# Order and cut of the opening loads in a two-layer decoder on one core

## The chip, the core and the metric

The kernel runs on one NeuronCore of a Trainium2 chip. The metric is the device time of one execution in microseconds, and the median of several runs is compared. The core has TensorE (PE, matrix products), VectorE (DVE), ScalarE (ACT), GpSimd (POOL) and SyncE (SP), each with its own queue of instructions, which it works off in order. They meet through semaphores. Transfers are issued from the queues of SyncE, ScalarE and GpSimd and are carried out by 16 DMA engines.

## The reference

Eight items of 256 tokens with 128 channels pass two layers. Every stage is added to its input and normalised:

```
x = ln(x + L0_attn(x))        # 16 heads of 64, causal
x = ln(x + L0_xattn(x, ctx))  # 16 heads of 8: causal self attention + attention to ctx
x = ln(x + L0_ffn(x))         # routing to 64 slots, a GRU step, slots attend to each other
x = ln(x + L1_attn(x))        # 16 heads of 64, causal, with rotary positions
x = ln(x + L1_xattn(x, ctx))  # 16 heads of 8 over ctx
x = ln(x + L1_ffn(x))         # 8 experts, top 2, capacity 512
```

The change touches how the first of these stages gets its operands. For layer 0 it is, for each item,

```
q, k, v = x @ wq.T, x @ wk.T, x @ wv.T      # 128 -> 1024 each, 16 heads of 64
p = softmax(causal(q @ k.T / 8)); out = concat(p @ v) @ wo.T
```

All of it is float32.

## The kernel before, in words

The work of the 64-wide attention is cut into *pairs*: two of the 16 heads of one item, whose queries, keys and values are 128 columns of the weights `a0_wq`, `a0_wk`, `a0_wv` (each 128 x 1024 float32, 512 KB). An item of one layer has 8 pairs, and `ATT` lists the order in which items and layers follow each other: item 0, 1, 2, 3 of layer 0, then item 0 of layer 1, and so on. Pair p passes these steps: `proj` (queries and keys, L1678), `v` (values, L1688), `score` (mask and scores, L1662, L1705, L1708), the maximum on VectorE (L1274, L1275), the exponentials on ScalarE (L1089), the reciprocal of the sums on VectorE (L1280), normalising on GpSimd (L963), two `turn` steps (transposes, L1717, with copies by VectorE at L1287 and by ScalarE at L1098), `vals` (L1728), and after eight pairs the output projection (L1742). In between run the pieces of the 8-wide attention, the slot routing, and at the end the experts.

The order on each engine is fixed when the kernel is built. `plan()` lists every step with its engine, an assumed length, the steps that it needs, a due time, and for some a time before which it may not begin (`opens`). `Plan.run` plays this through, and each engine takes the step with the earliest due time among those that are ready. Only the resulting order is used: the steps then wait for semaphores and for nothing else.

In the opening, SyncE issues the loads of `a0_wq` and `a0_wk` (semaphore `s_first`), then item 0's turned x, `xT`, and its rows, `xb` (one semaphore, `s_in[0]`), then `a0_wv` (`s_values`), the weights of the first layer's rest (SOON, L788), two contexts (L804), the weights of slot routing and of the second layer (REST, L835), and then the steps of its plan, of which the first two are the loads of items 1 and 2 (L781, L782). Turned x is what the projections read. The rows are read by VectorE when the output of the attention is added to them (L1308), after the output projection. ScalarE's queue loads the slot weights at the same time.

GpSimd makes the constants, waits for `s_first` at L900, and then does the steps of its plan. The first are `scale`, one for each pair of item 0, in which 128 columns of `a0_wq` are multiplied by 1/8 (L906); in the step with c = 0 there is another wait for `s_first` (L905). TensorE waits for `s_in[0]`, `s_first` and for scaling p before projection p. Among GpSimd's other steps are the fills, the last two of which write blanks of 2 MB each to the buffers `slots_d` (L935) and `sums_d` (L938) in HBM. VectorE has two memsets of ones in `hostS` (L1605) and the small steps from which the slot terms `crz` and `itau` are made (L1254 to L1262).

The two waits of GpSimd stand like this in the code before:

```
            pool.wait_ge(*s_first.at("w"))          # L900
            def scale_queries(c):
                if c == 0:
                    pool.wait_ge(*s_first.at("w"))  # L905
```

Of the kernel before, what the change touches and what calls it, by code (L numbers as in the profile page):

```python
# [15 lines left out]
P = 128  # L16
BATCH, SEQ, D = 8, 256, 128
# [4 lines left out]
E = NH * HD  # L22
# [143 lines left out]

ENDS = tuple(range(ROUTED))
RING = 6
UNIT, JOB = 8.13, 44.9
FIRST_HEAD, SECOND_HEAD = 38.0, 56.0  # L170
SLACK = {"x": 0.0, "head": 0.0, "chain": -25.0, "route": 49.0, "expert": 2000.0, "dense": 2100.0, "fill": 20.0}
# [70 lines left out]
def plan():  # L242
# [15 lines left out]
        add(P_, step, 0.3, [before, (G_, ("fill", "ones"))], 60.0, 1, [(V_, step)], opens=25.0)  # L258
        add(V_, step, 0.5, [(P_, step)], 60.0)
    for c in range(NC):  # L260
        add(G_, ("scale", c), 0.7, [c and (G_, ("scale", c - 1))], UNIT * c - 10, opens=7.0)
    for b in range(1, BATCH):
        add(S_, ("load", b), 1.2, [], UNIT * pair[0, b], lands=3.0, opens=max(35.0, UNIT * (pair[0, b] - 12)))

    def normed(name, made, t, extra=()):

        kind, b = name
        for_next = {"a0": None, "x0": "a0", "f0": "x0", "a1": "f0"}.get(kind)
        add(V_, ("sum", name), 1.6, [made] + [for_next and (G_, ("norm", (for_next, b)))] +
            [kind == "a0" and b and (S_, ("load", b))] + list(extra), chain(t))  # L270
        add(G_, ("sum", name), 0.75, [(V_, ("sum", name))], chain(t))
        add(V_, ("norm", name), 0.55, [(G_, ("sum", name))], chain(t))
        add(G_, ("norm", name), 0.72, [(V_, ("norm", name))], t) if kind in ("a0", "x0", "f0", "x1") else None
        add(P_, ("xT", name), 0.26, [(V_, ("norm", name))], chain(t), 1, [(A_, ("xT", name))])
        add(A_, ("xT", name), 0.38, [(P_, ("xT", name))], chain(t))

    for p in range(NPAIR):
        L, b = ATT[p // NC]
        t = UNIT * p + SLACK["x"]
        made = (A_, ("xT", ("f0", b))) if L else b and (S_, ("load", b))  # L280
        before = lambda engine, name, back, *more: p >= back and (engine, (name, p - back) + more)
        start = 0.0 if p else 8.5
        add(P_, ("proj", p), 0.9, [made, before(P_, "score", NQK), p < NC and (G_, ("scale", p)), before(P_, "proj", 1)],
            t - LEAD * UNIT, 1, [(A_, ("proj", p))], opens=start)
        if L:
# [7 lines left out]
        else:  # L293
# [5 lines left out]
        add(V_, ("sums", p), 0.2, [(A_, ("score", p))], t - UNIT)  # L299
        add(G_, ("sums", p), 1.7, [(V_, ("sums", p))], t)  # L300
        add(P_, ("v", p), 0.46, [made, before(P_, "vals", NV), before(P_, "v", 1)], t + UNIT / 2, 1, [(V_, ("v", p))],
            opens=start and 13.0)
        add(V_, ("v", p), 0.43, [(P_, ("v", p))], t + UNIT / 2)
        for r in range(2):
            engine = A_ if r in SCALAR_TURNS else V_
# [195 lines left out]
def build(nc, dram, out, places):  # L501

    with ExitStack() as ctx:
# [209 lines left out]

        s_first = signal("first_weights_loaded", 16)
        s_values = signal("value_weights_loaded", 16)
        s_slotw = signal("slot_weights_loaded", 16)
        s_soon = signal("soon_weights_loaded", 16)
        s_rest = signal("later_weights_loaded", 16)
# [1 line left out]
        s_late = signal("later_constants_made")  # L720
        s_fill = signal("fills_made")
        s_scaled = signal("queries_scaled")
        s_in = [signal(f"x_loaded{b}", 16) for b in range(BATCH)]
        s_ctx = [signal(f"context_loaded{b}", 16) for b in range(2)]
        s_swap = [signal(f"halves_swapped{b}", 16) for b in range(NROPE)]
        s_store = [signal(f"parts_stored{b}", 16) for b in range(2)]
# [47 lines left out]

        @block.sync
        def _(sync):
            for name in FIRST[:2]:
                sync.dma_start(*loads[name]).then_inc(*s_first.inc("w"))

            def load(b):  # L780
                sync.dma_start(xT[:, b], dram["xT"][b]).then_inc(*s_in[b].inc("x"))  # L781
                sync.dma_start(xb[:, tiles(b)], dram["x"][b].rearrange("(t p) d -> p t d", p=P))\  # L782
                    .then_inc(*s_in[b].inc("x"))

            load(0)
            sync.dma_start(*loads[FIRST[2]]).then_inc(*s_values.inc("w"))
            for name in SOON:
                sync.dma_start(*loads[name]).then_inc(*s_soon.inc("w"))  # L788

# [41 lines left out]

            for n in CTX_JOBS[:2]:
                load_context(n)
            for name in REST:
                sync.dma_start(*loads[name]).then_inc(*s_rest.inc("w"))  # L835
            for step in steps_of("SP"):
                what = step[0]
                if what == "load" and step[1] > 0:
                    load(step[1])
                elif what == "proj" and pair_of(step[1])[0] == 1:  # L840
                    swap_halves(step[1])
# [48 lines left out]
        def _(pool):  # L890
# [10 lines left out]

            def scale_queries(c):

                if c == 0:
                    pool.wait_ge(*s_first.at("w"))  # L905
                g.tensor_scalar(a0_wq[:, c * P:(c + 1) * P], a0_wq[:, c * P:(c + 1) * P], HD ** -0.5, None, ALU.mult)\  # L906
                    .then_inc(*s_scaled.inc(c))

# [325 lines left out]
        def _(dve):  # L1234
# [62 lines left out]
            def norm_sum(name):  # L1297
                kind, b = name
                m = norms.index(name) % NLN
                ts = tiles(b)  # L1300
                if kind == "a0":
                    dve.wait_ge(*s_in[b].at("x"))
                elif kind != "x1":
                    dve.wait_ge(*s_po.at(("xb", name)))
                key = ("y", name)
                dve.wait_ge(*G.filled(key))
                before = xa[:, ts, 0:D] if kind == "x1" else xb[:, ts]
                v.tensor_tensor(out=xb[:, ts], in0=before,  # L1308
                                in1=G.bank(key)[:, 0:NT * D].rearrange("p (t d) -> p t d", t=NT), op=ALU.add)\
                    .then_inc(*G.empties(key))  # L1310
                dve.wait_ge(*G.emptied(key))
                for t in range(NT):
                    ins = v.bn_stats(stats[:, m, t], xb[:, ts.start + t])
                link(ins, ("ln", name, "stats"))
                for t in range(NT):
                    ins = v.bn_aggr(mv[:, m, t], stats[:, m, t])
                link(ins, ("ln", name, "mv"))
                v.tensor_scalar(ve[:, m], mv[:, m, :, 1], EPS, None, ALU.add).then_inc(*s_dv.inc((("ln", name), "ve")))
# [331 lines left out]
        def _(pe):  # L1650
# [13 lines left out]
            def project(p):  # L1664
                L, b, c = pair_of(p)
                if c == 0:
                    if L == 0:
                        pe.wait_ge(*s_in[b].at("x"))
                    else:
                        pe.wait_ge(*G.emptied(("xT", ("f0", b))))  # L1670
                if p == 0:
                    pe.wait_ge(*s_first.at("w"))
                if p < NC:
                    pe.wait_ge(*s_scaled.at(p))
                key = ("qk", p)
                out_ = take(key)
                for w, m in enumerate((wq_[L], wk_[L])):
                    ins = t_.matmul(out_[:, w * SEQ:(w + 1) * SEQ], m[:, c * P:(c + 1) * P], xT[:, b], start=True, stop=True)  # L1678
                ins.then_inc(*G.fills(key))

            def values_of(p):
                L, b, c = pair_of(p)
                if p == 0:
                    pe.wait_ge(*s_values.at("w"))
                key = ("v", p)
                out_ = take(key)
                for t in range(NT):
                    ins = t_.matmul(out_[:, t * P:(t + 1) * P], xT[:, b, halves[t]], wv_[L][:, c * P:(c + 1) * P],  # L1688
                                    start=True, stop=True)
                ins.then_inc(*G.fills(key))  # L1690
# [443 lines left out]
```

## Time and profile before

| | |
|---|---|
| median of 3 runs | 1298.85 us (1297.32 to 1305.45) |
| the profiled execution's own time | 1302.91 us |
| its span, first to last instruction | 1300.0 us |
| instructions | 28948 |
| mean granted TensorE clock | 0.945 |
| TensorE busy | 1176.2 us (90%) |
| VectorE, ScalarE, GpSimd busy | 867.2, 756.7, 569.3 us |
| HBM read, written | 46.11 MB, 18.67 MB |

The span is 2.9 us shorter than the execution's own time. Busy shares are means over the whole span, in which stages with different limits follow each other. The times in the rows are microseconds from the start of the span, and all of them come from one execution.

### The profile page before, as it was taken

What the parts mean: (1) busy time and instruction counts of PE and PEld (TensorE: products, weight loads), DVE (VectorE), ACT (ScalarE), POOL (GpSimd) and SP (SyncE); (2) the same over time, 40 slices, a digit from 0 to 9 for tenths busy, and PEclk for the clock granted to TensorE, in tenths of its full rate; (3) what the DMA queues carried; (4) which work ended last, traced back from release to release, by engine and by line L of the source; (5) the groups of instructions that cost most, each with busy time, mean ns of one, the idle gap of its engine ahead of it and who ended that gap; (6) DMA issues with size and microseconds to landing.
All of it is one profiled execution on the core that took longest, in us unless ns stands there. A gap on an engine that the chain in (4) does not pass through costs nothing.

```text
span 1300.0 us, 28948 instructions
## 1 busy us (share of the span) xinstructions
PE 1176.2 (90%) x10042; PEld 874.9 (67%) x10042; DVE 867.2 (67%) x2504; ACT 756.7 (58%) x2244; POOL 569.3 (44%) x627
## 2 busy tenths in 40 slices
PE   5798999998998999999997998998998898886997
PEld 4577776776766776766766776766766676553776
DVE  3347668778577676766677588776778878655214
ACT  3454675765674665656554757555675675543434
POOL 4343222464243532555224355644564564514442
PEclk8899999999999899999899999998999999796999
DMA  6512201211111211221010242222231222132103
GB/s 201 159 36 74 76 28 32 82 47 49 52 42 53 64 39 42 58 79 59 15 39 18 73 135 57 74 64 55 54 86 50 55 78 60 37 115 78 31 31 92
DMA packets 73502, 83.53 MB, mean 64 GB/s; under 512 B 13475, under 2 KB 54076, under 8 KB 73360
## 3 DMA queue, kind: packets, MB, share of 16 engines
q1 hardware_dynamic: 69088, 73.64, 20.2%
q0 software_dynamic: 2976, 7.70, 2.0%
q8 instruction: 82, 1.34, 0.4%
q14 instruction: 60, 0.49, 0.1%
q10 hardware_dynamic: 1296, 0.36, 0.1%
HBM read 46.11 MB, written 18.67 MB: 50 GB/s over the span
## 4 chain that ended last, share of the span: by engine, by line
PE 65%; DVE 15%; ACT 5%; SPq 5%; issue 4%; DMA 3%; POOL 2%; POOLq 0%; ACTq 0%; DVEq 0%
PE banks L1678 7%; PE banks L1728 6%; PE banks L1829 6%; PE banks L1717 5%; PE banks L1742 4%; PE banks L1815 4%; PE banks L1688 3%; PE banks L1662 3%; PE banks L1708 3%; PE banks L1859 3%; PE banks L1705 3%; DVE nm L1363 3%; PE banks L1788 3%; PE banks L1971 2%; PE banks L1960 2%
## 5 line engine op out<-in xcount | busy, mean ns | idle before, releaser
L963 POOL TENSOR_TENSOR hostX<-hostX,rsum 128x256 f32<-128x256 f32 (+1 forms) x256 | 211.0, 845 | 320.7 <-DVE rsum L1280 305.3
L1187 ACT ACTIVATE hostP<-banks 128x512 f32<-128x512 f32 (+1 forms) x384 | 207.7, 569 | 68.0 <-PE banks L1815 37.2
L1089 ACT ACTIVATE hostX<-banks,nmax 128x128 f32<-128x128 f32 (+1 forms) x512 | 207.8, 425 | 24.2 <-DVE nmax L1275 23.3
L1363 DVE TENSOR_REDUCE nm<-banks 128x2 f32<-128x512 f32 x256 | 171.6, 684 | 48.1 <-PE banks L1788 47.1
L1717 PE MATMUL banks<-ident,hostX 128*128 128x128 f32 x768 | 133.8, 286 | 14.7 <-POOL hostX L963 5.3
L1728 PE MATMUL banks<-hostX 128*64 128x256 f32 (+1 forms) x1024 | 117.0, 349 | 6.3 <-DVE nm L1363 2.7
L949 POOL TENSOR_TENSOR hostX<-hostX,w_rope 128x512 f32<-128x512 f32 x64 | 90.1, 1408 | 56.0 <-DMA hostX<-hostX 51.5
L1717 PEld LDWEIGHTS banks<-ident,hostX 128*128 128x128 f32 x768 | 90.7, 146 | 34.9 <-issue 18.9
L1098 ACT ACTIVATE hostX<-banks 128x384 f32<-128x384 f32 x128 | 62.8, 491 | 87.9 <-PE banks L1717 87.1
L1788 PE MATMUL banks<-hostS 72*128 72x256 bf16 x512 | 104.0, 291 | 6.1 <-DVE nm L1363 2.8
L1089 ACT ACTIVATION_READ_ACCUMULATOR hostX<-banks,nmax 128x1 f32 x512 | 108.5, 212 | 0.0
L1815 PE MATMUL banks<-hostS 75*128 75x256 bf16 x512 | 100.6, 286 | 6.3 <-DMA hostS<-nmp 5.7
L1829 PE MATMUL banks<-hostP,va 128*32 128x256 f32 (+1 forms) x1536 | 101.6, 384 | 5.0 <-ACT hostP L1187 2.9
L1274 DVE TENSOR_REDUCE nmax<-banks 128x2 f32<-128x256 f32 x128 | 53.6, 419 | 77.7 <-PE banks L1708 77.1
L1728 PEld LDWEIGHTS banks<-hostX 128*64 128x64 f32 x1024 | 65.9, 141 | 55.1 <-issue 27.4
L955 POOL TENSOR_TENSOR hostX<-hostX 128x512 f32<-128x512 f32 x64 | 81.3, 1270 | 47.9 <-issue 32.7
L1678 PE MATMUL banks<-xT,w_a_wq 128*128 128x256 f32 x256 | 85.8, 419 | 15.5 <-DMA xb<-in_x 15.2
L1662 PE MATMUL banks<-mask,identb 128*128 128x128 bf16 x768 | 85.4, 223 | 7.2 <-ACT hostX L1089 7.1
L1275 DVE TENSOR_REDUCE nmax<-banks 128x2 f32<-128x512 f32 x128 | 86.9, 679 | 0.0
L1287 DVE COPY hostX<-banks 128x384 f32<-128x384 f32 x128 | 70.5, 550 | 24.5 <-PE banks L1717 23.7
L1688 PE MATMUL banks<-w_a_wv,xT 128*128 128x128 f32 x512 | 84.3, 289 | 1.6 <-DVE hostX L1287 1.1
L1125 ACT ACTIVATE og<-banks 128x256 f32<-128x256 f32 x96 | 37.0, 386 | 78.7 <-PE banks L1829 78.5
(353 smaller groups left out, 2629.7 us busy)
## 6 DMA issues: line engine op xcount, KB each, us to landing
hostX<-hostX SPq DMA_DIRECT2D x256, 64.0 KB, 2.0
hostS<-parts_d SPq DMA_DIRECT2D x48, 288.0 KB
hostS<-parts_d SPq DMA_DIRECT2D x144, 96.0 KB
parts_d<-part SPq DMA_DIRECT2D x48, 192.0 KB, 2.3
slots_d<-hostP POOLq DMA_DIRECT2D x1, 2080.0 KB, 15.9
hostX<-slots_d SPq DMA_DIRECT2D x8, 260.0 KB, 5.7
sums_d<-hostP POOLq DMA_DIRECT2D x1, 2048.0 KB, 18.0
hostS<-sums_d SPq DMA_DIRECT2D x6, 256.0 KB, 4.0
```

The source lines that it names most:

```text
L963: ins = g.tensor_tensor(out=here, in0=here, op=ALU.mult, in1=rsum[:, p % 2, t].unsqueeze(2).to_broadcast([P, 2, hi - lo]))
L1089: ins = a.activation(probs[:, p % NPR, r, lo:hi], xs[:, r, lo:hi], ACT.Exp, bias=nmax[:, p % 2, t, r:r + 1], accum_out=sums[:, p % 2, t, r ...
L1187: a.activation(px[:, m % NPX, 0:width], G.bank(key)[:, 0:width], ACT.Exp)\
L1363: ins = v.tensor_reduce(nm[:, n % 2, :, h], s.rearrange("p (t n) -> p t n", t=2), AX.X, ALU.max, negate=True)
L1662: return t_.matmul(out, identb[:], m[:], start=first, stop=not first, skip_group_check=True)
L1678: ins = t_.matmul(out_[:, w * SEQ:(w + 1) * SEQ], m[:, c * P:(c + 1) * P], xT[:, b], start=True, stop=True)
L1688: ins = t_.matmul(out_[:, t * P:(t + 1) * P], xT[:, b, halves[t]], wv_[L][:, c * P:(c + 1) * P], start=True, stop=True)
L1717: ins = t_.transpose(out_[:, j * P:(j + 1) * P], probs[:, p % NPR, r, j * P:(j + 1) * P], ident[:])
L1728: ins = t_.matmul(out_[HD * r:HD * r + HD, at:SEQ], vv[:, p % NV, kt, HD * r:HD * r + HD], probsT[:, p % NPT, r, lo:hi], start=(kt == 0), ...
L1788: ins = t_.matmul(s[:, t * SEQ:(t + 1) * SEQ], qh[:, halves[t]], kh, start=True, stop=True)
L1815: ins = t_.matmul(s[:, t * SEQ:(t + 1) * SEQ], kh[:, halves[t]], qh, start=True, stop=True)
L1829: ins = t_.matmul(out_[32 * j:32 * j + 32, at:SEQ], vslice(n)[:, kt, c0:c0 + 32], px[:, (HG * q + j) % NPX, lo:hi], start=(kt == 0), stop= ...
```

## The change: the loads, the semaphores and the constants of the plan

Turned x of item 0 is loaded first and by itself. The three weights are each cut in two, columns 0 to 255 (OPENING, two pairs) and 256 to 1023; the first parts of all three are issued, then the second parts, and then the rows of x of item 0. The first parts have semaphores of their own, `s_open` and `s_open_values`; `s_first` and `s_values` now stand for the second parts. Turned x and rows of each item have separate semaphores: TensorE waits for the first, VectorE for the second. Item 1 is loaded behind the two contexts and ahead of REST, outside the plan. In the plan, the first projection may begin at 5.5 and not 8.5, the first values at 8 and not 13, the first two scalings at 5 and the other six at 8 and not 7; item 1's load is no longer a step.

```diff
+OPENING = 2 * P
@@ plan
-        add(G_, ("scale", c), 0.7, [c and (G_, ("scale", c - 1))], UNIT * c - 10, opens=7.0)
-    for b in range(1, BATCH):
+        add(G_, ("scale", c), 0.7, [c and (G_, ("scale", c - 1))], UNIT * c - 10, opens=5.0 if c < OPENING // P else 8.0)
+    for b in range(2, BATCH):
...
-            [kind == "a0" and b and (S_, ("load", b))] + list(extra), chain(t))
+            [kind == "a0" and b > 1 and (S_, ("load", b))] + list(extra), chain(t))
...
-        made = (A_, ("xT", ("f0", b))) if L else b and (S_, ("load", b))
+        made = (A_, ("xT", ("f0", b))) if L else b > 1 and (S_, ("load", b))
...
-        start = 0.0 if p else 8.5
+        start = 0.0 if p else 5.5
...
-            opens=start and 13.0)
+            opens=start and 8.0)
@@ SyncE
-            for name in FIRST[:2]:
-                sync.dma_start(*loads[name]).then_inc(*s_first.inc("w"))
...
-            load(0)
-            sync.dma_start(*loads[FIRST[2]]).then_inc(*s_values.inc("w"))
+            load_turned(0)
+            for lo, hi, qk, values in ((0, OPENING, s_open, s_open_values), (OPENING, E, s_first, s_values)):
+                for name in FIRST[:2]:
+                    sync.dma_start(loads[name][0][:, lo:hi], loads[name][1][:, lo:hi]).then_inc(*qk.inc("w"))
+                sync.dma_start(loads[FIRST[2]][0][:, lo:hi], loads[FIRST[2]][1][:, lo:hi]).then_inc(*values.inc("w"))
+            load_rows(0)
             for name in SOON:
                 sync.dma_start(*loads[name]).then_inc(*s_soon.inc("w"))
...
             for n in CTX_JOBS[:2]:
                 load_context(n)
+            load(1)
             for name in REST:
                 sync.dma_start(*loads[name]).then_inc(*s_rest.inc("w"))
@@ GpSimd, scale_queries
-                if c == 0:
-                    pool.wait_ge(*s_first.at("w"))
+                if c in (0, OPENING // P):
+                    pool.wait_ge(*(s_first if c else s_open).at("w"))
@@ VectorE, norm_sum
-                    dve.wait_ge(*s_in[b].at("x"))
+                    dve.wait_ge(*s_rows_in[b].at("x"))
@@ TensorE, project and values_of
-                        pe.wait_ge(*s_in[b].at("x"))
+                        pe.wait_ge(*s_turned[b].at("x"))
...
-                if p == 0:
-                    pe.wait_ge(*s_first.at("w"))
+                if p in (0, OPENING // P):
+                    pe.wait_ge(*(s_first if p else s_open).at("w"))
...
-                if p == 0:
-                    pe.wait_ge(*s_values.at("w"))
+                if p in (0, OPENING // P):
+                    pe.wait_ge(*(s_values if p else s_open_values).at("w"))
```

Here `load_turned(b)` and `load_rows(b)` issue the two loads of an item, and `load(b)` both.

## Rows read from the trace of the kernel before

**Rows 1.** The page: TensorE's busy time, and the chain's shares by engine.

```profile
PE 1176.2 (90%) x10042; PEld 874.9 (67%) x10042; DVE 867.2 (67%) x2504; ACT 756.7 (58%) x2244; POOL 569.3 (44%) x627
...
PE 65%; DVE 15%; ACT 5%; SPq 5%; issue 4%; DMA 3%; POOL 2%; POOLq 0%; ACTq 0%; DVEq 0%
```

**Rows 2.** The chain of waits in pieces: start us, length us, what.

```profile
35.48 15.99 DMA xb<-in_x
...
439.18 3.21 DMA hostX<-hostX
```

**Rows 3.** TensorE's waits, 0 to 60 us: us in total, times, longest.

```profile
PE banks L1678 <- DMA xb<-in_x: 15.2, 2, 9.0
```

**Rows 4.** Timeline, 46 to 64 us: start us, busy us, engine, line; idle before, in brackets.

```profile
46.62 1.61 POOL L963 TENSOR_TENSOR hostX<-hostX,rsum 128x256 f32<-128x256 f32 x2 [2.28 <-DVE rsum L1280]
51.52 1.22 PE L1678 MATMUL banks<-xT,w_a_wq 128*128 128x256 f32 x2 [6.26 <-DMA xb<-in_x]
...
55.37 0.87 PE L1728 MATMUL banks<-hostX 128*64 128x256 f32 x8
...
60.31 0.70 PE L1678 MATMUL banks<-xT,w_a_wq 128*128 128x256 f32 x2
...
61.28 0.49 PE L1717 MATMUL banks<-ident,hostX 128*128 128x128 f32 x3
...
62.05 0.49 PE L1717 MATMUL banks<-ident,hostX 128*128 128x128 f32 x3
...
63.66 0.87 PE L1728 MATMUL banks<-hostX 128*64 128x256 f32 x8
```

**Rows 5.** Timeline, 13 to 35 us: transfers issued by SyncE and GpSimd.

```profile
13.76 1.11 SPq L804 DMA_DIRECT2D ctxT<-in_ctxT  x2
...
33.88 1.75 POOL L938 DMA_DIRECT2D sums_d<-hostP  x1
...
34.15 1.29 SPq L781 DMA_DIRECT2D xT<-in_xT  x1
```

**Rows 6.** DMA issues, 30 to 60 us: KB each, us from issue to landing.

```profile
sums_d<-hostP POOLq DMA_DIRECT2D x1, 2048.0 KB, 18.0
```

**Rows 7.** Windows: length, PE, PEld, DVE, ACT, POOL busy us, PEclk, DMA share, GB/s.

```profile
51.50:54.00 2.50, 2.48 (x7) 1.98 (x8) 0.00 (x0) 0.00 (x0) 0.00 (x0) 0.50 0.02 5
```

**Rows 8.** DMA issues, 0 to 12 us, as in rows 6.

```profile
w_a_wv<-in_a_wv SPq DMA_DIRECT2D x1, 512.0 KB, 7.5
...
xT<-in_xT SPq DMA_DIRECT2D x1, 128.0 KB, 5.1
```

**Rows 9.** Timeline of the opening, 1 to 10 us.

```profile
1.72 0.43 SPq L781 DMA_DIRECT2D xT<-in_xT  x1
...
2.67 0.57 SPq L786 DMA_DIRECT2D w_a_wv<-in_a_wv  x1
...
6.53 3.03 POOL L906 TENSOR_SCALAR w_a_wq<-w_a_wq 128x128 f32<-128x128 f32 x6 [4.21 <-DMA w_a_wk<-in_a_wk]
...
8.97 1.19 PE L1678 MATMUL banks<-xT,w_a_wq 128*128 128x256 f32 x2 [8.97 <-DMA xb<-in_x]
```

**Rows 10.** Timeline of VectorE, 16 to 40 us: memsets, maxima, the reciprocal behind `crz`.

```profile
16.12 3.47 DVE L1605 MEMSET hostS<- 32x4096 bf16 x1 [0.91 <-issue]
...
22.61 3.47 DVE L1605 MEMSET hostS<- 32x4096 bf16 x1 [0.91 <-issue]
...
26.68 0.39 DVE L1274 TENSOR_REDUCE nmax<-banks 128x2 f32<-128x256 f32 x1
...
33.78 0.42 DVE L1274 TENSOR_REDUCE nmax<-banks 128x2 f32<-128x256 f32 x1 [1.05 <-PE banks L1708]
...
39.10 0.18 DVE L1280 RECIPROCAL rsum<-sums 128x4 f32<-128x4 f32 x1
```

**Rows 11.** First readers of SOON (timeline) and REST (line L981: ns, first to last start us).

```profile
69.57 3.73 PE L1742 MATMUL banks<-w_a_wo,hostX 128*128 128x128 f32 x32
...
L981 POOL TENSOR_TENSOR xb<-xa,w_f_bo x8: 680/686/1063, 188.7 to 982.6; 128x256 f32<-128x256 f32 x8
```

More of the change, by code:

```diff
@@ L715, in build @@
         s_values = signal("value_weights_loaded", 16)
+        s_open = signal("opening_columns_loaded", 16)
+        s_open_values = signal("opening_value_columns_loaded", 16)
         s_slotw = signal("slot_weights_loaded", 16)
@@ L722, in build @@
         s_scaled = signal("queries_scaled")
-        s_in = [signal(f"x_loaded{b}", 16) for b in range(BATCH)]
+        s_turned = [signal(f"turned_x_loaded{b}", 16) for b in range(BATCH)]
+        s_rows_in = [signal(f"x_rows_loaded{b}", 16) for b in range(BATCH)]
         s_ctx = [signal(f"context_loaded{b}", 16) for b in range(2)]
@@ L776, in _, with load_turned, load_rows @@
         def _(sync):
-            for name in FIRST[:2]:
-                sync.dma_start(*loads[name]).then_inc(*s_first.inc("w"))
-            def load(b):
-                sync.dma_start(xT[:, b], dram["xT"][b]).then_inc(*s_in[b].inc("x"))
-                sync.dma_start(xb[:, tiles(b)], dram["x"][b].rearrange("(t p) d -> p t d", p=P))\
-                    .then_inc(*s_in[b].inc("x"))
-            load(0)
-            sync.dma_start(*loads[FIRST[2]]).then_inc(*s_values.inc("w"))
+            def load_turned(b):
+                sync.dma_start(xT[:, b], dram["xT"][b]).then_inc(*s_turned[b].inc("x"))
+            def load_rows(b):
+                sync.dma_start(xb[:, tiles(b)], dram["x"][b].rearrange("(t p) d -> p t d", p=P))\
+                    .then_inc(*s_rows_in[b].inc("x"))
+            def load(b):
+                load_turned(b)
+                load_rows(b)
+            load_turned(0)
[4 more added lines that the diff above has]
+            load_rows(0)
             for name in SOON:
@@ L837, in _ @@
                 what = step[0]
-                if what == "load" and step[1] > 0:
+                if what == "load":
                     load(step[1])
```

## The prediction

> **What bounds the kernel now.** I read the page first. TensorE is busy for 90% of the span and holds 65% of the chain that ended last [rows 1]. So a microsecond taken from TensorE's path tends to reach the end, and one taken from a queue is worth only what TensorE waited for it. Next I read the chain of waits piece by piece. Nearly all of its pieces are matmuls of at most 5 us; the longest piece by far is a transfer of 15.99 us, the rows of x of the second item, from 35.48 to 51.48 [rows 2]. The waits of TensorE in the first 60 us name that tensor twice, 15.2 us in all: 9.0 us at the start and, by subtraction, 6.2 us at the second item [rows 3]. These are the two places that the change aims at.
>
> The second is plain in the timeline. SyncE issues the second item's turned x only at 34.15, after every weight, and GpSimd had issued the 2 MB blanking of `sums_d` at 33.88 [rows 5]. That write took 18.0 us to land [rows 6], and the small load came in under it. TensorE stood for 6.26 us ahead of 51.52 [rows 4].
>
> The first is a chain. GpSimd starts to scale the queries' weights at 6.53, when the second weight has landed; TensorE starts at 8.97, and what it waits for is the rows of x [rows 9]. These share a semaphore with turned x, though no matmul here reads them.
>
> **The second item (L781, L835).** The two loads of item 1 move ahead of the weights in REST, to right behind the two context loads, which SyncE begins at 13.76 [rows 5]. They issue near 16 and are wanted near 44. Had they taken as long as the slowest load of the opening quoted here, 7.5 us [rows 8], they would be there at 24. So the wait of 6.26 us goes whole. The clock goes with it: after the wait the granted clock is 0.50 over 2.5 us [rows 7], the 1.2 GHz level. From the restart at 51.52 to the end of the next pair's scores, where the product with the values starts, it took 55.37 - 51.52 = 3.85 us; the same instructions took (61.28 - 60.31) + (63.66 - 62.05) = 2.58 us at full clock [rows 4]. That is another 1.27 us.
>
> What is late next? Behind projection 8 TensorE turns the second head of a pair whose first head is already turned, so nothing holds it. The pair after that is normalised by GpSimd from 46.62 to 48.23 [rows 4]; without the wait its turn would come at about 45.3 + 2.6 + 0.8 + 1.0 = 49.7 (the last two are values and the next projection). That cover is 1.4 us thick, so I cost it at nothing. **Term 1: 7.5 us.** It is bounded below by 5.8, if that cover fails by as much again and 1.7 us is waited for, and above by 7.5.
>
> **What the moved loads pass.** SyncE issues two instructions more ahead of REST and three more ahead of SOON (two splits of the queries' and keys' weights, one of the values'), an issue about every 0.47 us, as two of them lie between 1.72 and 2.67 [rows 9]. SOON comes 1.4 us later and REST 2.4 us. SOON is first waited for by the output projection at 69.57, and a bias of REST is first added at 188.7 [rows 11], so both are hidden by tens of microseconds. The rows of x of item 0 now come after all of the three weights; VectorE reads them first after the output projection, past 73. The third item's loads are still issued under the blanking and land near 52, with its end (33.88 + 18.0); they are wanted eight pairs after the second item's start, near 78. All of these cost nothing. The semaphore for scaling columns 2 to 7 adds a wait to GpSimd's queue, on data already landed by then.
>
> **The opening: what the split really frees.** TensorE now waits for turned x and 256 columns of two weights, 384 KB, which are first in the queue. But it also waits for `s_scaled`, that GpSimd's scaling makes, and GpSimd has two waits on `s_first`. The diff changes the one inside `scale_queries`. The other, at L900, ahead of the whole list of steps, stays as it is, and `s_first` now means the *remaining* 768 columns of queries and keys. So the first scaling still needs both whole weights, and I expect the split to gain nothing of its own. What is left is that TensorE no longer waits for the rows of x.
>
> The remaining keys' columns are the sixth issue of SyncE, with 1,280 KB up to and including them. Before, turned x landed at 1.72 + 5.1 = 6.82 with 1,152 KB so far, the rows of x by 8.97 with 1,280 KB and the values' weight at 2.67 + 7.5 = 10.17 with 1,792 KB [rows 8, 9]. The rows of x come in 512-byte pieces and the new ones in 3 KB pieces, so I take 7.7, between the first two. One scaling takes 3.03 / 6 = 0.51 us [rows 9]. TensorE starts at 8.25, 0.7 earlier. Bounds: 7.3 (+1.6 us) if they land with turned x, 10.7 (-1.7 us) if with the values' weight.
>
> A rule speaks against cutting loads up. The Trainium skill (DMA: Bandwidth & Descriptors, sections Anatomy of one DMA and Rules for kernel authors) gives each transfer a fixed cost of some 2 us and advises to coalesce. Read as paid by each of the six transfers in turn, it would put the landing, an estimate from that page's figures, at 0.8 + 6 x 2.0 + 3.0 = 15.8. The trace disagrees: turned x landed at 6.82, within 0.3 us of the scaling that the weight issued before it released.
>
> **The order written by the planner.** The same constants (5.5 for the first projection, 5 and 8 for scaling, 8 for values) are fed to the planner, so the order on each engine can change. Following its rules through the first 35 us, I get these swaps. On VectorE the reciprocal of pair 0 comes ahead of the first memset of `hostS` (planned open at 14), and pair 0's turned copy ahead of the second. On TensorE and ScalarE projection 5 comes before the exponentials of pair 2, and `c1` falls behind the turns of pair 2. The planned time from pair 3 on is 0.8 to 0.9 us earlier in an unchanged order. The planner's rule has hardly any absolute times after that (the loads of items 3 to 7), so a uniform shift keeps the order, and I expect the rest of the kernel to be issued as before.
>
> Price of the swaps: a memset takes 3.47 us and has 0.91 us ahead of it; they ran from 16.12 and 22.61 [rows 10]. Behind pair 0's exponentials the first would run from some 17.7 to 21.2, and the second from about 23.9 to 27.4. So the maximum of pair 2 comes at 28.0 and not 26.68 [rows 10], 1.3 late. Against it pair 0's values are out of the way by then, which in the old order come behind the second memset. Walking on with measured durations I get the maximum of pair 3 at 32.8 to 33.8, against 33.78 [rows 10]. Then the reciprocal of pair 3 no longer stands behind the chain of small steps for `crz` and `itau`, as it did at 39.10 [rows 10]; worth 0.5. **Term 2: 1.5 us** for start and swaps together, bounded by -3.0 (-1.7 and -1.3) and by +4.5 (1.6, two for earlier pairs, 0.9 for the idle time at `crz`).
>
> **Sum.** 7.5 + 1.5 = 9.0 us. The profiled execution took 1302.91 us for its span of 1300.0, and would take 1293.9. It stands 4.1 us above the median of 1298.85, so the median comes to 1289.8, which I round to **1290**, 0.7% faster. The forecast's own spread is 1286 to 1295.
>
> **Rivals.**
> - *Given back.* The wait of TensorE ran down the backlog of others, and without it later waits come forward: the normalised probabilities at the next pairs, or a changed order farther on. For it: VectorE and ScalarE hold 20% of the chain [rows 1]. Against it: a wait at one place in a static order is paid once, and after the stall two pairs took 63.66 - 55.37 = 8.29 us [rows 4], and I see no wait of TensorE in them. If 7 of 9 are lost: 1297.
> - *A lucky order.* The order diverges after all and some TensorE waits fall away, 6 us more: 1284. Nothing in the trace prices it.
> - *Slower.* The order diverges and steps of layer 1 are placed so that the swap of halves by a transfer through SyncE is exposed: 3.21 us on the chain at 439 [rows 2]. There are 64 such pairs. Three more exposed use up the gain, and seven and more are over 1%; one more for each of 8 items is 25.7 us, so 1298.85 + 16.7 = 1315.5.
> - *The split does what it says.* If GpSimd were free to scale with the first columns, TensorE would start near 5.3, 3 us before my 8.25: 1287. L900 speaks against it.
> - *Each small transfer pays in turn*, by a queue that completes one after the other. The first matmul comes 7 us later and takes the gain of term 1: 1297. The rule of the Trainium skill named above would have it so; the landing at 6.82 speaks against it.
>
> **How the numbers follow.** The forecast has 0.58, given back 0.20, lucky order 0.10, slower 0.06, split works 0.03, transfers in turn 0.03. The range of 8 in 10 leaves out the slower case and the far edges of the others: 1282 to 1300. About 1% (13 us) is what a measurement of this kernel can tell from no change. Over 1% faster, below 1285.9, are most of the lucky order, and the upper edge of forecast and split: 0.14. Over 1% slower is most of the slower case: 0.05. Within 1%: 0.81.
>
> **What would show it.** No TensorE wait at projection 8, and a granted clock that stays up there: term 1. The first scaling at 7.2 to 8.5, released by the keys' weight, and the first matmul half a microsecond on, still 3 us after turned x is there: the wait at L900. The memsets from 17.7 and 24: the swaps. Every step past 60 us earlier by 7 to 10 us, in the same order: the sum. It is wrong if the offset shrinks along the span, if the order of TensorE changes past 60 us, or if the first scaling comes at 5.

## The result and the profile after

The changed kernel has a median of 1289.98 us (1282.09 to 1299.39, 22 runs) against 1296.74 us of the kernel before (22 runs). The medians are 6.8 us apart. The ratio is 0.9942, with a 95% interval of 0.9922 to 0.9963: 0.6% or 7.5 us faster, with 4.8 and 10.1 as ends. The forecast was 9.0 us, a median of 1290, and most of its chance on a change within 1%. The median came out as forecast, but in part by luck: the kernel before has a median 2.1 us lower over these 22 runs than over the 3 that the forecast started from, and one of the two terms had the wrong sign. The opening was to gain 1.5 us and lost 2.1.

The page of the profiled execution (1295.77 us by its own time): span, TensorE's busy time, the chain's shares.

```profile
span 1292.6 us, 28952 instructions
...
PE 1172.4 (91%) x10042; PEld 872.6 (68%) x10042; DVE 867.9 (67%) x2504; ACT 758.2 (59%) x2244; POOL 569.4 (44%) x627
...
PE 67%; DVE 16%; issue 5%; ACT 5%; POOL 3%; SPq 2%; DMA 2%; POOLq 0%; ACTq 0%; DVEq 0%
```

The transfer of 15.99 us [rows 2] is gone from the chain, and the shares of transfers and SyncE's queue fall from 3% and 5% to 2% each. TensorE's waits in the first 60 us (us in total, times, longest):

```profile
PE banks L1690 <- POOL w_a_wq L918: 10.6, 1, 10.6
PE banks L1740 <- DVE hostX L1299: 3.5, 1, 3.5
PE banks L1729 <- POOL hostX L975: 2.1, 2, 1.5
PE banks L1674 <- ACT hostX L1101: 0.9, 1, 0.9
```

There were 15.2 us of waiting for the rows of x [rows 3]; now there is no wait at projection 8, but the first wait is 10.6 us and not 9.0, and it is for GpSimd's scaling. The timeline of the opening shows what held it, and what follows (start us, busy us, engine, line; idle before, in brackets):

```profile
3.14 0.43 SPq L795 DMA_DIRECT2D w_a_wk<-in_a_wk  x1
...
9.78 3.53 POOL L918 TENSOR_SCALAR w_a_wq<-w_a_wq 128x128 f32<-128x128 f32 x7 [7.46 <-DMA w_a_wk<-in_a_wk]
...
10.59 1.19 PE L1690 MATMUL banks<-xT,w_a_wq 128*128 128x256 f32 x2 [10.59 <-POOL w_a_wq L918]
...
20.53 3.47 DVE L1617 MEMSET hostS<- 32x4096 bf16 x1 [0.91 <-issue]
...
24.03 0.42 DVE L1286 TENSOR_REDUCE nmax<-banks 128x2 f32<-128x256 f32 x1
...
26.42 3.47 DVE L1617 MEMSET hostS<- 32x4096 bf16 x1 [0.91 <-issue]
...
45.60 0.42 DVE L1286 TENSOR_REDUCE nmax<-banks 128x2 f32<-128x256 f32 x1 [1.14 <-PE banks L1720]
...
49.75 0.42 DVE L1286 TENSOR_REDUCE nmax<-banks 128x2 f32<-128x256 f32 x1 [1.00 <-PE banks L1720]
```

GpSimd waits for the *second* part of the keys' weight, issued at 3.14 and landed by 9.78. Its first part was there long before (KB each, us from issue to landing, 0 to 12 us):

```profile
w_a_wk<-in_a_wk SPq DMA_DIRECT2D x1, 384.0 KB, 6.6
...
xT<-in_xT SPq DMA_DIRECT2D x1, 128.0 KB, 2.2
...
w_a_wk<-in_a_wk SPq DMA_DIRECT2D x1, 128.0 KB, 3.6
```

Turned x was there at 3.0, and the first keys' columns at 1.72 + 3.6 = 5.3. TensorE stood until 10.59, 5.3 us more, for data that its first two projections do not read and for the first scaling behind them.

**The ruler for all that follows** is the start of VectorE's first reduction for each pair (L1274 before, L1286 here). Each kernel has one for each of the 128 pairs, so two kernels can be laid side by side pair by pair. The steps past the opening are in the same order in both (on TensorE from the 39th of 2,053 steps on, on the other engines likewise past their first few). The last swap on TensorE is at item 1's first projection: with its load no longer a step of the plan, projection 8 goes ahead of the values of pair 7. Starts in us; the offset to before is in parentheses:

```
pair                      0       1       2       3       4       5       6      16
before                14.19   20.69   26.68   33.78   39.19   43.54   55.48  106.17
changed               15.86   24.03   30.35   34.66   41.46   45.60   49.75  100.45
                     (+1.67) (+3.34) (+3.67) (+0.88) (+2.27) (+2.06) (-5.73) (-5.72)
split frees scaling   11.14   19.30   25.62   29.93   36.73   40.87   45.02   95.72
item 1 alone          13.74   20.23   26.21   33.57   38.98   43.33   47.48   98.16
opening alone         15.33   23.49   29.82   34.12   40.92   45.06   51.45  102.16
whole weights         13.19   21.36   27.86   33.14   38.90   43.03   47.17   97.86
order of before       16.12   22.62   28.60   35.98   41.40   45.75   49.90  100.61
memsets first         11.26   16.01   20.62   24.76   29.81   35.54   39.88   90.57
whole, memsets first  14.47   19.08   23.69   27.84   32.88   38.62   42.96   93.64
blanks late           13.69   20.19   26.17   34.44   39.86   44.20   48.35   99.06
cut in the middle     16.68   24.85   31.18   35.74   42.83   46.96   51.11  101.82
held, cut at 256      14.92   23.09   29.59   34.91   40.66   44.80   48.95   99.66
held, cut in middle   15.28   23.57   29.89   34.20   41.01   45.14   49.29  100.00
```

From pair 6 to pair 16 each offset stays within 0.03 us. So what is gained or lost in the first 50 us is passed on whole, that far.

Each row is one execution, and the start itself varies. Before, item 1 alone and blanks late issue the same opening loads and have pair 0 at 13.69 to 14.19. Changed, opening alone and order of before share the changed loads and have it at 15.33 to 16.12. Differences of half a microsecond between single rows at pair 0 are therefore not read as effects below; steps between pairs of one row, such as that from pair 5 to pair 6, do not carry this scatter.

### The profile page after: what moved, and what is told of

The parts are those of the page before. It is cut to its first block, busy times and chain, and to the rows that moved or that the text cites. A ratio compares the mean times of both kernels' runs of the same rounds, so it can differ in the third digit from the quotient of the medians.

```text
span 1292.6 us, 28952 instructions
## 1 busy us (share of the span) xinstructions
PE 1172.4 (91%) x10042; PEld 872.6 (68%) x10042; DVE 867.9 (67%) x2504; ACT 758.2 (59%) x2244; POOL 569.4 (44%) x627
## 4 chain that ended last, share of the span: by engine, by line
PE 67%; DVE 16%; issue 5%; ACT 5%; POOL 3%; SPq 2%; DMA 2%; POOLq 0%; ACTq 0%; DVEq 0%
PE banks L1690 7%; PE banks L1740 6%; PE banks L1841 6%; PE banks L1729 5%; PE banks L1754 4%; PE banks L1827 4%; PE banks L1700 4%; PE banks L1674 4%; PE banks L1871 3%; PE banks L1720 3%; PE banks L1717 3%; DVE nm L1375 3%; PE banks L1800 3%; PE banks L1983 2%; PE banks L1972 2%
## 5 line engine op out<-in xcount | busy, mean ns | idle before, releaser
L1286 DVE TENSOR_REDUCE nmax<-banks 128x2 f32<-128x256 f32 x128 | 53.6, 419 | 72.2 <-PE banks L1720 71.5
L1690 PE MATMUL banks<-xT,w_a_wq 128*128 128x256 f32 x256 | 84.5, 413 | 10.8 <-POOL w_a_wq L918 10.6
```

## The experiments

**Item 1 alone.** The kernel before; the two loads of item 1 issue ahead of REST, and the step leaves the plan.

```diff
-    for b in range(1, BATCH):
+    for b in range(2, BATCH):
         add(S_, ("load", b), ...)
...
             for n in CTX_JOBS[:2]:
                 load_context(n)
+            load(1)
             for name in REST:
```

> The kernel before with item 1's two loads ahead of REST and taken out of the plan, nothing else changed: opening loads, semaphores and constants of the plan as before. Theory: the opening stays as before (first matmul 8.97, maximum of pair 5 at 43.54), there is no wait of TensorE at projection 8, and the maximum of pair 6 comes at 47.7 to 48.0 and not 55.48; the offset of 7.5 to 7.8 us to the kernel before stays to the end, time 1289. That is 2 us better than the whole change at pair 16. Rival (given back): the offset shrinks below 5 us by pair 16, since the wait had only run down a backlog.

The two starts in VectorE's timeline:

```profile
43.33 0.42 DVE L1275 TENSOR_REDUCE nmax<-banks 128x2 f32<-128x256 f32 x1 [0.89 <-PE banks L1709]
...
47.48 0.42 DVE L1275 TENSOR_REDUCE nmax<-banks 128x2 f32<-128x256 f32 x1 [1.00 <-PE banks L1709]
```

The offset goes from -0.21 to -8.00, a step of 7.79 us, and is still -8.01 at pair 16. In the changed kernel it goes from +2.06 to -5.73: 7.79 as well. The ratio is 0.9957 (0.9928 to 0.9985), an interval that holds the 8 us. The theory holds, and "given back" falls up to pair 16.

**The opening alone.** The changed kernel with item 1's loads back in the plan.

```diff
-    for b in range(2, BATCH):
+    for b in range(1, BATCH):
         add(S_, ("load", b), 1.2, [], UNIT * pair[0, b], lands=3.0, opens=max(35.0, UNIT * (pair[0, b] - 12)))
...
-            load(1)
             for name in REST:
```

> The changed kernel with item 1's loads back in the plan, behind REST: only the opening is changed. Theory (the opening costs 2.1 us by pair 5, and item 1 then lands under the blanking again, which is itself issued 3.5 us later): maximum of pair 5 at 45.6, TensorE waits at projection 8 until 53 to 55.5, the offset to the kernel before at pair 16 is +1.5 to +4 us, time 1298.5 to 1301. Rival, my forecast of the opening: 1.5 us faster than before at pair 5, time 1295.

The opening costs 1.52 us by pair 5, somewhat less than the 2.1 of the theory, and my forecast of a gain falls. But the time did not rise: the offset at pair 16 is -4.0, and the ratio 0.9944 (0.9909 to 0.9979). Both theories missed this. TensorE's wait at projection 8, the issues ahead of it, and turned x's time to landing:

```profile
33.25 1.97 POOL L946 DMA_DIRECT2D slots_d<-hostP  x1 [0.32 <-POOL hostP L942]
...
34.78 2.26 SPq L782 DMA_DIRECT2D xT<-in_xT  x1
...
36.80 1.75 POOL L949 DMA_DIRECT2D sums_d<-hostP  x1
...
49.19 0.70 PE L1689 MATMUL banks<-xT,w_a_wq 128*128 128x256 f32 x2 [2.09 <-DMA xT<-in_xT]
```

```profile
xT<-in_xT SPq DMA_DIRECT2D x1, 128.0 KB, 14.4
```

Before, the same load:

```profile
xT<-in_xT SPq DMA_DIRECT2D x1, 128.0 KB, 14.1
```

The wait is 2.09 us and not 6.26, for turned x and not for its rows. The semaphores of turned x and rows are separate for item 1 too, so TensorE goes on at 49.19 and not at 51.52; and with the later opening it gets there later and waits less. The load itself is no faster: turned x took 14.4 us here, although it was issued 2.0 us ahead of the blanking of `sums_d`, and 14.1 us in the kernel before. The blanking of `slots_d`, issued at 33.25, was already under way. The prediction named `sums_d` alone. The two parts of the change therefore overlap: alone they give 8.0 and 4.0 at pair 16, together 5.7.

**Without GpSimd's wait.** The changed kernel less one line.

```diff
                             pattern=[[-1, P]], channel_multiplier=1).then_inc(*s_const.inc("c"))
-            pool.wait_ge(*s_first.at("w"))
```

> The changed kernel without GpSimd's wait for s_first at the top of its program (L912 there); the planner's order is identical to the changed kernel's. Theory (that wait alone keeps the split from working): the first scaling follows the landing of the first 256 key columns, which came at 5.3 in the changed kernel, and not 9.78; the first matmul starts at 6.1 and not 10.59; the maximum of pair 0 comes at 11.4 and not 15.86, and all maxima up to pair 16 and beyond come 4 to 4.5 us earlier than in the changed kernel, 10 us earlier than before. Time about 1285.5. Rival (the second parts of the weights hold projection 2, or the memsets set the pace anyway): the first matmul at 6.1, but less than 2 us of it is left at pair 5.

GpSimd and TensorE in its timeline:

```profile
5.01 1.05 POOL L917 TENSOR_SCALAR w_a_wq<-w_a_wq 128x128 f32<-128x128 f32 x2 [2.70 <-DMA w_a_wk<-in_a_wk]
5.82 1.19 PE L1689 MATMUL banks<-xT,w_a_wq 128*128 128x256 f32 x2 [5.82 <-POOL w_a_wq L917]
...
9.36 2.51 POOL L917 TENSOR_SCALAR w_a_wq<-w_a_wq 128x128 f32<-128x128 f32 x5 [3.29 <-DMA w_a_wk<-in_a_wk]
...
11.02 0.70 PE L1689 MATMUL banks<-xT,w_a_wq 128*128 128x256 f32 x2
```

The order of all steps is that of the changed kernel; the first matmul comes 4.77 us earlier, and every maximum from pair 0 to pair 16 by 4.72 to 4.74 us. The second parts land at 9.36, ahead of projection 2 at 11.02, so they hold nothing. Time 1282.28 us, ratio 0.9910 (0.9879 to 0.9942). One stale line took 4.7 us of what the split was made for.

**Whole weights.** The changed kernel with turned x first, then the three weights uncut, then the rows of x; the waits on the semaphores of the first parts become waits on those of the whole weights (not shown).

```diff
-            for lo, hi, qk, values in ((0, OPENING, s_open, s_open_values), (OPENING, E, s_first, s_values)):
+            for lo, hi, qk, values in ((0, E, s_first, s_values),):
```

> The changed kernel with the three weights loaded whole behind turned x (512 KB each, 4 KB pieces) and the rows of x behind them; GpSimd's wait stays, the order of the steps is identical to the changed kernel's. Theory (the rows of 1 KB and the two more transfers slow the queue: 155 to 200 GB/s between 3 and 6 us, against 311 to 388 before): the keys' weight lands by 6.9 and not 9.7, the first matmul starts at 7.7 and not 10.59, the maximum of pair 5 comes 2.5 to 3 us earlier than in the changed kernel, at 42.8, time 1287. Rival (the same bytes take the same time however cut, and something else delays the sixth transfer): the first matmul at 9.5 or later.

The first scaling comes at 7.33 and the first matmul at 8.14, 2.5 us earlier, and pair 5 at 43.03, 2.6 us earlier. Ratio 0.9922 (0.9892 to 0.9953). The same loads in the kernel "whole weights, memsets first" below let the first scaling begin at 8.03, and the kernels cut at column 256 with GpSimd's wait have it at 9.18 to 9.78. So with that wait in place the cut costs 1.2 to 2.5 us of start; the intervals of the two ratios, 0.9922 and 0.9942, overlap too far to show it in the time. I had put down the loss to the 1 KB pieces. The windows from 3 to 5 us seem to say so (length; busy PE, PEld, DVE, ACT, POOL; PEclk, DMA share, GB/s), first before, then whole weights behind turned x, then changed:

```profile
3.00:4.00 1.00, 0.00 (x0) 0.00 (x0) 0.00 (x0) 0.00 (x0) 0.00 (x0) 1.00 0.98 388
4.00:5.00 1.00, 0.00 (x0) 0.00 (x0) 0.00 (x0) 0.00 (x0) 0.00 (x0) 1.00 1.06 379
```

```profile
3.00:4.00 1.00, 0.00 (x0) 0.00 (x0) 0.00 (x0) 0.00 (x0) 0.00 (x0) 1.00 0.90 313
4.00:5.00 1.00, 0.00 (x0) 0.00 (x0) 0.00 (x0) 0.00 (x0) 0.00 (x0) 1.00 1.03 332
```

```profile
3.00:4.00 1.00, 0.00 (x0) 0.00 (x0) 0.00 (x0) 0.00 (x0) 0.00 (x0) 1.00 0.72 182
4.00:5.00 1.00, 0.00 (x0) 0.00 (x0) 0.00 (x0) 0.00 (x0) 0.00 (x0) 1.00 0.94 155
```

The second execution with whole weights has 293 and 280 GB/s there, and the other kernels cut at 256 have 136 to 234.

**Cut in the middle.** Pieces of 2 KB, otherwise the changed kernel. The times from which the planner allows the scalings are kept as they were (not shown), so the order of steps is the same.

```diff
-OPENING = 2 * P
+OPENING = 4 * P
```

> The changed kernel with the weights cut in the middle (columns 0 to 511 and 512 to 1023, pieces of 2 KB) and not at column 256; six transfers as in the changed kernel, GpSimd's wait and the order of all steps as there. 1,408 KB lie up to and including the keys' second part, against 1,280 KB with the cut at 256 and 1,152 KB with whole weights. Theory (pieces of 1 KB move at half the rate): the first scaling comes at 7.8 to 8.6, earlier than the 9.2 to 9.8 with the cut at 256 although more bytes lie ahead. Rival (the number of transfers delays the sixth): 9.2 or later.

The first scaling comes at 10.83, later than with the cut at 256. The theory falls: the size of the pieces is not the cause by itself. Up to 10.83 some 2.5 MB had been moved (the sum of its windows), where about 1.8 MB lay ahead, its own and ScalarE's counted in. The rest was issued behind it.

**Later transfers held back.** SyncE waits for the keys' second part before it issues the values' second part and all behind it; once with the cut at 256, once in the middle.

```diff
                     sync.dma_start(loads[name][0][:, lo:hi], loads[name][1][:, lo:hi]).then_inc(*qk.inc("w"))
+                if lo:
+                    sync.wait_ge(*s_first.at("w"))
                 sync.dma_start(loads[FIRST[2]][0][:, lo:hi], loads[FIRST[2]][1][:, lo:hi]).then_inc(*values.inc("w"))
```

> The changed kernel (cut at 256, GpSimd's wait kept, same order of steps), but SyncE waits for the keys' second part before it issues the values' second part and all behind it. Theory (transfers issued behind share the engines with the sixth: 2.10 MB had been moved when it landed in the changed kernel, of which 1,600 KB or 1.64 MB were its own, those ahead and ScalarE's): the first scaling comes when about 1.64 MB are moved, by the changed kernel's windows at 8.4 to 8.7 and not 9.2 to 9.8. Rival (the small pieces and the rate of 155 to 200 GB/s alone make it late): still 9.2 or later.

> The kernel with the weights cut in the middle, with the same wait of SyncE ahead of the values' second part. Theory (sharing with transfers behind): the first scaling came at 10.83 with 2.5 MB moved and now comes near 1.77 MB, at 8.3 to 8.9, two microseconds earlier. Rival (the number of transfers ahead of it, whatever comes behind): 10 or later.

GpSimd's first scaling, cut in the middle, without and with the hold:

```profile
10.83 1.55 POOL L918 TENSOR_SCALAR w_a_wq<-w_a_wq 128x128 f32<-128x128 f32 x3 [8.51 <-DMA w_a_wk<-in_a_wk]
```

```profile
8.59 0.33 SPq L798 DMA_DIRECT2D w_a_wv<-in_a_wv  x1
8.66 3.53 POOL L920 TENSOR_SCALAR w_a_wq<-w_a_wq 128x128 f32<-128x128 f32 x7 [6.34 <-DMA w_a_wk<-in_a_wk]
```

Cut in the middle, the hold brings it from 10.83 to 8.66: what is issued *behind* a transfer delays it. That is one execution each, but 2.2 us is three times the 0.6 to 0.7 us by which this start differs between executions with the same loads. The rival, that the number of transfers ahead makes it late, falls with it, as that number is the same in both. With the cut at 256 it comes at 9.04, against 9.18 to 9.78 in the kernels that have this cut and keep the wait: a gain of 0.1 to 0.7 us, less than I expected (8.4 to 8.7) and not clear of that scatter. There the queue moves 138 to 264 GB/s from 3 to 6 us even with the later transfers held. I take it that at that cut the small pieces cost the larger part; that is not shown, and how the two add up stays open.

The Trainium skill (DMA: Bandwidth & Descriptors, section Queues, rings and completion order) has descriptors of one ring consumed in order but free to finish out of order. The kernel cut in the middle agrees. SyncE issued the values' first part at 2.19 and the queries' second part at 2.66, and the later one landed first, at 8.26 against 8.42 (us from issue to landing, in that order):

```profile
w_a_wv<-in_a_wv SPq DMA_DIRECT2D x1, 256.0 KB, 6.2
```

```profile
w_a_wq<-in_a_wq SPq DMA_DIRECT2D x1, 256.0 KB, 5.6
```

Whether this is also how the later transfers cost the 2.2 us is not shown. The advice of the Trainium skill (the same page, section Rules for kernel authors) to coalesce pointed the right way: the whole weights were 1.2 to 2.5 us better. The 2 us that the Trainium skill gives a transfer there (section Anatomy of one DMA, for transfers that GpSimd issues; these are SyncE's) are not paid by one transfer after the other here, as turned x landed at 3.0 and the next transfer at 3.55.

**The order of before.** The changed kernel with the planner's constants of before.

```diff
-        add(G_, ("scale", c), ..., opens=5.0 if c < OPENING // P else 8.0)
+        add(G_, ("scale", c), ..., opens=7.0)
-        start = 0.0 if p else 5.5
+        start = 0.0 if p else 8.5
-            opens=start and 8.0)
+            opens=start and 13.0)
```

> The changed kernel with the planner's constants of before (7, 8.5 and 13): the new loads, the old order of the opening steps. Theory (the changed order of the memsets costs pairs 1 and 2 a lot and pair 5 hardly anything): the maximum of pair 1 comes 6.5 us after that of pair 0, as in the kernel before, and not 8.2 us after; pair 5 comes 29.4 to 29.6 us after pair 0 and not 29.8. Rival (the order is the main cause of the later opening): pair 5 comes 1.5 us or more earlier after pair 0 than in the changed kernel.

Pair 1 comes 6.50 us after pair 0 as before, and 8.17 in the changed order. Pair 5 comes 29.63 after pair 0, against 29.35 before and 29.74 changed, so with the new loads the two orders differ by 0.1 us at pair 5. The changed order loses 1.7 us at pair 1 and wins it back by pair 3. The rival falls.

**Memsets first.** In the kernel without GpSimd's wait the two memsets open the plan:

```diff
-        add(V_, ("ones rows", s), 2.0, [], 30.0, opens=14.0)
+        add(V_, ("ones rows", s), 3.5, [], -100.0, opens=0.0)
```

> The kernel without GpSimd's wait, and in the plan the two memsets of hostS open at 0, first in due time and 3.5 us long, so that VectorE does them before any maximum. Theory (with the loads out of the way the opening is a chain of single steps over VectorE, in which two memsets with their 0.91 us ahead take up to 8.8 us): VectorE has done both by 9, the maximum of pair 1 comes at about 15.5 and not 19.3, that of pair 5 at 34 to 37 and not 40.87, and the time is 1276 to 1279. Rival (the memsets lie beside GpSimd's and ScalarE's steps and only 0 to 1.5 us of them counts by pair 5): pair 5 at 39.5 or later, time 1281.

VectorE's timeline:

```profile
1.71 3.47 DVE L1616 MEMSET hostS<- 32x4096 bf16 x1 [1.71 <-PEq L2135]
...
5.99 3.47 DVE L1616 MEMSET hostS<- 32x4096 bf16 x1 [0.80 <-issue]
...
16.01 0.42 DVE L1285 TENSOR_REDUCE nmax<-banks 128x2 f32<-128x256 f32 x1 [0.85 <-PE banks L1719]
...
35.54 0.39 DVE L1285 TENSOR_REDUCE nmax<-banks 128x2 f32<-128x256 f32 x1
```

Pair 5 comes 5.3 us earlier than without memsets first, and the offset to before at pair 16 is -15.6. The planner also moved other steps of the first 35 us in answer to this edit (ScalarE has its order of before again), so the 5.3 us belong to the memsets' place and to these moves together. Going back to the order of before, in the experiment above, was worth 0.1 us at pair 5. Median 1277.87 us, ratio 0.9868 (0.9841 to 0.9895): the best of the kernels here, 1.3% faster than before.

**Whole weights, memsets first.**

> The weights loaded whole behind turned x, the wait of GpSimd kept (it is then for the same loads), and the memsets first. Theory: the first matmul at 8.1 as with whole weights alone; from there the same chain as with the memsets first, so pair 5 comes 2 to 2.5 us later than there, at 36.5 to 39, and the time lies between that and the kernel with the split and without the wait: 1279 to 1281. Rival: the memsets gain nothing, pair 5 at 43.

The first scaling came at 8.03 and pair 5 at 38.62, 3.1 us behind the kernel with the split; ratio 0.9916 (0.9885 to 0.9947), median 1282.62. The median is 1.6 us above the expected range, but its interval holds the offset of 12.5 us at pair 16. Both have the same order of steps. Once its wait is gone, the split is worth its cut.

**Blanks late.** The kernel before, with the two blanks allowed from 60 us.

```diff
-        add(G_, ("fill", what), ..., SLACK["fill"], opens=12.0)
+        add(G_, ("fill", what), ..., SLACK["fill"], opens=60.0 if what in ("slots", "sums") else 12.0)
```

> The kernel before with the two 2 MB blanks allowed by the plan from 60 us on only; item 1's loads stay behind all weights, issued at 34.15. Theory (the long landing of item 1 is the blanking, not its place in the queue): turned x and rows of item 1 land in 3 to 6 us, by 42, no wait of TensorE at projection 8, the maximum of pair 6 at 47.5 to 48 as if they were loaded early. Rival (the place behind REST alone makes them late): TensorE still waits at projection 8, by 2 us or more.

The DMA issues from 33 to 60 us:

```profile
xT<-in_xT SPq DMA_DIRECT2D x2, 128.0 KB, 3.3
xb<-in_x SPq DMA_DIRECT2D x2, 128.0 KB, 3.6
```

Behind all the weights and issued at the same point, item 1 lands in 3.3 and 3.6 us and not in 14 to 16. TensorE has no wait there, and the step of the offset is 0.66 + 7.13 = 7.79, the same as with the loads moved. The order on TensorE is here that of the kernel before throughout, so the swap at projection 8 in the other kernels is worth nothing. The wait was the blanking's, of the two buffers together, and moving the blanks cures it as well.

## Why the prediction was right or wrong

**Term 1, the second item: right.** 7.5 us forecast, 7.79 measured from pair 5 to pair 6 in the changed kernel, with item 1 alone and with the blanks late. The 6.26 of idle time and the slow restart account for it (6.26 + 1.27 = 7.53) to within 0.3 us, and nothing came late behind it: the cover of 1.4 us at GpSimd's next normalising held. The granted clock at projection 8 of the changed kernel, at 46.28, is 1.00 where it was 0.50 [rows 7]:

```profile
46.00:48.00 2.00, 2.00 (x17) 1.68 (x14) 0.84 (x3) 1.60 (x8) 0.14 (x1) 1.00 1.09 153
```

What the prediction did not see is that the separate semaphores would have cured part of this wait by themselves (opening alone).

**The wait at L900: right.** The first scaling was released by the keys' second part, and taking the line away freed 4.7 us. That rival was priced at 3 us, as I had the landing too early in my own case.

**Term 2, the opening: wrong.** The step that failed is the landing of the keys' second part: 7.7 forecast, and the scaling that it releases began at 9.78 (9.18 in the opening alone, 9.56 with the order of before). I read it off the bytes ahead of it, at the rate of the old queue. The runs showed that the cut queue moves fewer bytes (182 and 155 GB/s where whole weights had 313 and 332), and that transfers issued behind delay one too (2.2 us with the cut in the middle). With the late landing the first matmul came 1.62 us late and not 0.7 early; that is at the edge of my bound of -1.7. The walk over the swaps was right in its parts: memsets at 20.53 and 26.42 (17.7 and 23.9 forecast, each later by the 2.3 us of the start and a little more), a large loss at pair 2 that is gone by pair 3. What it left out is pair 1, which already comes 1.7 us late behind the first memset, in addition to the start. And it put a gain of 0.5 us on the reciprocal at `crz` where there is a loss: from pair 3 to pair 4 the offset goes from +0.88 to +2.27, with the chain of small steps still ahead of pair 4's maximum. In all -2.1 against +1.5: of these 3.6 us, 2.3 are the start (10.59 and not 8.25) and some 1.2 the swaps.

**The order past the opening: right.** The steps are the same, and the offset holds to pair 16. But it is 5.7 us there and not the 7 to 10 that the prediction named as its sign.

**The sum.** At pair 16 it is 5.7 and not 9.0. The median's 7.5 us contain more than that. In the profiled pair of executions the offset wanders after pair 16, to -2.4 at pair 48 and to -9.2 at pair 72, with the same steps in the same order. The windows of pairs 56 to 64, before and changed:

```profile
467.00:550.00 83.00, 77.86 (x687) 58.16 (x686) 58.41 (x178) 50.48 (x149) 28.28 (x33) 0.96 0.15 42
```

```profile
461.50:541.00 79.50, 74.21 (x681) 55.59 (x680) 58.12 (x176) 50.05 (x148) 27.90 (x32) 1.00 0.15 43
```

The granted clock is 0.96 in the one and 1.00 in the other. From pair 56 to pair 64 it took 82.4 us before (467.11 to 549.49) and 79.5 changed (461.49 to 541.03). Over all runs of this study a kernel's time falls by 8.4 us for each 0.01 of mean granted clock. Set to a clock of 0.955 by that slope the means are 1294.3 us for before (47 runs) and 1290.1 for changed (22 runs), 4.2 us apart. That takes away too much. The mean clocks differ by 0.002, and the wait that is gone had itself lowered the clock: it was 0.50 from 48 to 54 us, and half of 6 us in 1300 is 0.002. Before, 48 to 50 us; the rest is in [rows 7]:

```profile
48.00:50.00 2.00, 0.00 (x0) 0.00 (x0) 0.00 (x0) 0.00 (x0) 0.23 (x1) 0.50 1.01 369
```

So what is shown for the change is the 5.7 us at pair 16, give or take the half microsecond by which openings with the same loads differ. They lie within the interval of 4.8 to 10.1 us. Whether the change does anything beyond them the runs do not tell, as the offset wanders behind pair 16, and at pairs 56 to 64 it does so with the granted clock of the two executions. The forecast of 1290 was hit with a term of the wrong sign in it, from a starting median that was 2.1 us too high.

## What to carry to other kernels

A load that is late is not always late by its place in the queue: look at what the DMA engines move while it is under way, and at all that its semaphore covers. When a load is split, go through every wait on the old semaphore; one left behind made the opening's loads cost 1.6 us of start where they would have gained 3.2. In an opening that is a chain of single steps, try work that needs nothing (here two memsets) at its very front.

## What I had not expected

- A transfer lands later through those issued behind it: with the cut in the middle, the scaling that it releases began at 10.83 and 8.66 us with and without them.
- A small load issued 2.0 us ahead of one 2 MB blank, but behind another, took 14.4 us all the same; with both out of the way it took 3.3.
- Cutting 512 KB weights into 128 and 384 KB, behind the same turned x, lowered the rate from 313 and 332 to 182 and 155 GB/s between 3 and 5 us, with the DMA engines still 72% and 94% busy.
- A memset of 3.47 us on VectorE had 0.8 to 0.91 us of issue ahead of it at every place where it followed other work.
- Executions of one kernel differ by 17 us (1282.09 to 1299.39), and the mean granted clock goes with it, 0.944 at the slowest and 0.964 at the fastest.
